# Leaving out the ScalarE guard copies on the loaded weight tiles of the shared FFN

## The diff under test

The guard copy after each up-weight load and the one after each down-weight load are left out. The matmuls then list the weight buffer with the DMA itself as its writer. Loads, buffers, matmuls and all else are as they were.

```diff
@@ up part, after the load of upg_ap[gb]
-            B.step("scalar", lambda s, gb=gb: s.copy(
-                g_guard[:].bitcast(BF16), upg_ap[gb][:, 4088:4096]),
-                reads=[b_upg[gb]], writes=[b_upg[gb], b_gsink_s])
@@ down part, after the load of dng_ap[ob]
-            B.step("scalar", lambda s, ob=ob: s.copy(
-                g_guard[:].bitcast(BF16), dng_ap[ob][:, 4088:4096]),
-                reads=[b_dng[ob]], writes=[b_dng[ob], b_gsink_s])
```

## The program it belongs to

```python
x = x + attn(layernorm(x), ...)
# ffn(xf = layernorm(x)):
lat = xf @ fc1_w.T
out_e = relu2(lat @ w1[e].T) @ w2[e].T          # for each expert e, weighted into comb
routed = comb @ fc2_w.T
shared = relu2(xf @ up_w.T) @ down_w.T          # up_w: 4096 x 1024, down_w: 1024 x 4096
x = x + routed + shared                         # relu2(x) = max(x, 0) ** 2
```

## The kernel as it stood

| what | value |
|---|---|
| median time (2 runs) | 1969.12 us (1968.54 to 1969.7) |
| the profiled execution's own time | 1967.78 us |
| its span on the slowest core | 1966.1 us (cores 1946.0 to 1966.1) |
| TensorE matmul busy | 1348.1 us (69%) |
| VectorE busy | 613.4 us (31%) |
| ScalarE busy | 432.4 us (22%) |
| chain that ended last | PE 59%, DVE 16%, issue 10%, DMA 8%, ACT 6% |
| granted TensorE clock, 1500 to 1550 us (an up part) | 1.00 of full speed |
| granted TensorE clock, 1550 to 1600 us (a down part) | 0.97 |
| DMA, from 1350 us on | mean 128 GB/s on this core |

### One profiled run, no edit

The page is one execution under the profiler, slowest core; times in us unless marked ns, Lnnn a source line. Parts: engine busy times, 40 slices in busy tenths (PEclk is TensorE's granted clock), DMA queues, the critical chain, the costliest instruction groups (busy, mean ns, idle before and its releaser), DMA issues.

```text
span 1966.1 us, 17923 instructions; the slowest of 8 cores (1946.0 to 1966.1 us)
## 1 busy us (share of the span) xinstructions
PE 1348.1 (69%) x5606; PEld 596.1 (30%) x5713; DVE 613.4 (31%) x963; ACT 432.4 (22%) x777; POOL 47.1 (2%) x59
## 2 busy tenths in 40 slices
PE   2521798993004966922378888888788888888877
PEld 1300343441001434400133333333333333333333
DVE  2265101117783010446314656652001101100200
ACT  1511111001215542021135233223002102201301
POOL 0000000001100010000000000000000000000000
PEclk9855898996556986955589889989898998998998
DMA  3202302657930046220002121114553562554553
GB/s 91 87 0 32 54 1 35 97 83 86 98 30 22 1 72 164 88 84 0 0 1 27 28 33 23 22 44 145 119 132 118 141 159 102 134 128 128 150 125 90
DMA packets 137612, 146.20 MB, mean 74 GB/s; under 512 B 38322, under 2 KB 121650, under 8 KB 136498
## 3 DMA queue, kind: packets, MB, share of 16 engines
q1 hardware_dynamic: 71296, 83.92, 15.9%
q0 software_dynamic: 58736, 44.06, 15.2%
q10 hardware_dynamic: 7490, 17.07, 2.7%
HBM read 163.90 MB, written 33.55 MB: 100 GB/s over the span
## 4 chain that ended last, share of the span: by engine, by line
PE 59%; DVE 16%; issue 10%; DMA 8%; ACT 6%; ACTq 1%; DVEq 1%; POOLq 0%; SPq 0%
PE pbank L1083 12%; PE pbank L1122 10%; PE pbank L501 8%; PE pbank L496 8%; PE pbank L1012 6%; DVE P L990 3%; PE pbank L1145 2%; PE pbank L699 2%; DVE P L414 2%; DVE P L418 2%; DMA P<-x 2%; PE pbank L1115 2%; DVE P L567 2%; PE pbank L974 2%; DVE P L997 1%
## 5 line engine op out<-in xcount | busy, mean ns | idle before, releaser
L496 PE MATMUL pbank<-P,PW 128*128 128x512 bf16 x738 | 287.4, 389 | 199.2 <-ACT P L614 147.5
L501 PE MATMUL pbank<-P,PW 128*128 128x512 bf16 x768 | 297.7, 388 | 1.6
L1083 PE MATMUL pbank<-P,PW 128*128 128x512 bf16 x1001 | 229.6, 385 | 35.6 <-ACT g_guard L1073 34.5
L496 PEld LDWEIGHTS pbank<-P,PW 128*128 128x128 bf16 x768 | 76.5, 100 | 296.8 <-issue 211.1
L1083 PEld LDWEIGHTS pbank<-P,PW 128*128 128x128 bf16 x1024 | 99.3, 99 | 165.1 <-issue 54.6
L1095 DVE TENSOR_TENSOR P<-P 128x512 bf16<-128x512 bf16 x128 | 54.4, 425 | 260.9 <-ACT P L1092 224.6
L1012 PE MATMUL pbank<-P,PW 128*128 128x512 bf16 x501 | 119.2, 398 | 18.6 <-DVE P L997 18.1
L974 PE MATMUL pbank<-P,PW 128*128 128x512 bf16 x502 | 126.7, 415 | 0.9 <-issue 0.4
L1092 ACT ACTIVATE P<-pbank 128x512 bf16<-128x512 f32 x128 | 76.4, 597 | 204.0 <-PE pbank L1083 204.0
L1122 PE MATMUL pbank<-P,PW 128*128 128x512 bf16 x504 | 118.4, 392 | 0.6 <-issue 0.2
L370 PE MATMUL pbank<-P,c_ones128b 128*128 128x512 bf16 x62 | 27.1, 609 | 132.5 <-DVE P L358 132.0
(11 more groups left out here) (121 smaller groups left out, 1136.3 us busy)
## 6 DMA issues: line engine op xcount, KB each, us to landing
PW<-upTb_d SPq DMA_DIRECT2D x32, 1024.0 KB, 5.5
P<-x SPq DMA_DIRECT2D x8, 1024.0 KB, 4.9
upTb_d<-upT POOLq DMA_DIRECT2D x8, 1024.0 KB, 10.3
downTb_d<-downTr POOLq DMA_DIRECT2D x8, 1024.0 KB, 10.6
P<-x SPq DMA_DIRECT2D x16, 512.0 KB, 4.9
x_d<-P ACTq DMA_DIRECT2D x8, 1024.0 KB, 5.2
P<-x_d ACTq DMA_DIRECT2D x32, 256.0 KB, 6.4
out<-P POOLq DMA_DIRECT2D x16, 512.0 KB, 2.9
```

The costliest lines, as they stand in the source:

```text
L496: last = t.matmul(pb[bi][:], wB[:, c * 1024 + e * 128: c * 1024 + (e + 1) * 128], cur, start=(c == 0), stop=False)
L501: last = t.matmul(pb[bi][:], wA[:, c * 1024 + e * 128: c * 1024 + (e + 1) * 128], sh, start=False, stop=(c == NCH - 1))
L1083: last = t.matmul(pb[bk][:], upg_ap[gb][:, (dd * 4 + l) * 128: (dd * 4 + l + 1) * 128], y2_c[dd][:, tb * 512:(tb + 1) * 512], start=(dd == ...
```

## Expected

In the shared FFN TensorE sets the pace and its matmul groups wait for guard copies. Savings of 34 us (up) and 35 us (down) sum to 69 us, or 1900 us; 3 us given back makes 1903 us, range 1892 to 1922 us.

## Timing with the edit

New time over old: 0.9602, so faster.

With the guard copies left out the kernel took 1896.0 us (median), and 1886.08 us at the lowest, against 1970.72 us before: a ratio of 0.9602, interval 0.9581 to 0.9624, or about 78 us less. It is clearly faster. The medians are over all executions; the ratios here leave out those in which the cores of one die ran at a lower clock than the others.

What follows compares the result with a forecast made beforehand.

Steps and rivals of the forecast that it cites:

- The guards of the up part: Shared FFN, up part: guards queued behind the previous group's Relu idle TensorE 1.08 us per group; 34 of 34.5 us go.
- the 49.1 us that TensorE idled before the down steps: Shared FFN, down part: 35 us go, about 14 stay, as every second step waits about 0.6 us for its load.
- the last square: First down step of a block: still waits some 1.4 us for the last Relu and square.
- The granted clock: Shared FFN, up and down parts: clock already near full, so nothing added for it.
- 3 us were given back: Loads overlap more as eight cores read faster: 3 us taken off the 69 us gain.
- The rival ending: Down loads stretch to about 10 us, up loads past 7.07 us; about 1940 us, within 2%, chance 0.07.

## Review

### Why the prediction was right, and by what it fell short

The forecast was 1903 us in a range of 1892 to 1922 us, faster by over 2%; the median is 1896.0 us. Direction, cause and range held, the range only just: the ratio of 0.9602 on the 1969.12 us of before is 1891 us. Some 78 us went where 66 were forecast. The main cause of the outcome: matmuls waited for a ScalarE copy that stood, in an in-order queue, behind work which itself waited for TensorE, so nearly every load boundary put TensorE, ScalarE and (in the down part) VectorE in series. With the same copies made by GpSimd the shared FFN took 569.3 us against 639.3 before and 560.4 without them. With the copies of the down part on ScalarE but the residual loads' issue taken out of their way, the down parts took 266.8 us, as without copies, against 303.7.

- The guards of the up part were forecast to cost 34.5 us, of which 34 would go. With the up guards alone put back the stage took 40.0 us more. The step was right in cause and short by 6 us in size. The term was taken from the idle column, and that counts a gap from the modelled end of the last matmul, which is 0.379 us after its start, while running matmuls follow each other every 0.216 us. A group began every 8.15 us before and needs 6.91 us in an unbroken stretch, so a restart cost 1.24 us and not the 1.08 us of the column, 38 us for 31 of them. The Trainium skill says in "Perfetto Trace Analysis", section "Tensor Engine Instruction (MATMUL, LD_WEIGHTS)", that the end of a matmul is estimated from its size and not observed; the two periods agree with that, and the periods are what to count by. The same section of the Trainium skill calls ScalarE's execution queue strictly first in, first out, which is how the guard behaves in every row here.
- Of the 49.1 us that TensorE idled before the down steps about 14 were forecast to stay, the loads' landing being the new limit on every second step. The kind of wait is right, the regularity less so: in the first down part after the change the eight steps wait 1.70, 0, 0.76, 0.34, 0, 0, 0 and 1.07 us, all but the first put down to the transfers; with the up guards back alone they wait 1.85, 0, 1.26, 0, 1.50, 0, 0 and 1.41 us. 17.8 us stayed, 11.2 of them put down to the loads, whose landing lengthened from 8.3 to 8.5 us in the median, and 6.5 to the last square, 1.6 to 1.7 us a block and not 1.4. In idle time 31 us went and not 35, and 28 us if core 1 is read in both kernels.
- The granted clock was called near full in these parts, and nothing was added for it. This is the step that failed. The mean of a 50 us stretch on core 0 (0.97) hid a fall in its first 10 us, which read 0.83. In the kernel before, the first down step of a block came after a stall of 2.5 to 3.0 us and then ran slow in all 32 cases (8 cores, 4 blocks): on core 1 its 32 matmuls took 8.35 us in the first block instead of 7.07. After the change the stall was 1.6 to 1.7 us and none of the 32 ran slow. With the down guards alone put back 16 of 32 did, with the up guards alone none. Busy time of TensorE in this stage fell from 541.2 to 524.9 us on core 1 for the same matmuls. By groups, 10.2 of these 16.3 us are in the down part's matmuls (the shared ones of one buffer from 120.0 to 113.1 us, the routed ones from 36.1 to 32.8), which is the clock; 5.8 us are in the up part's (232.9 to 227.1), and of those most are no clock but its restarts, each of which counts 0.16 us more of busy time.
- 3 us were given back for loads that would slow each other. The landings did lengthen, but by little, and that is within the 17.8 us above.

So on core 1 about 61 us came from idle time and 16 from busy time, 77 us in its windows over the stage, where the forecast had 69 from idle time alone and took 3 back. Two misses partly cancel: idle time gave 8 us less than that, and busy time 16 us that the forecast had not counted, so part of the nearness is luck. The rival ending, in which the transfers stretch until the waits come back, did not happen: median landings grew by 0.1 to 0.7 us (up) and 0.2 us (down), and only 0.7 us of idle time stayed before the up groups.

The share of the clock can be estimated from the down steps' own lengths: beyond 7.93 us each they took 8.8 us a core in the kernel before (mean of cores 0, 1, 3 and 5) and next to nothing after. That is about 9 of the 36 us by which the down parts shrank. It stays an estimate, as no run held the stalls and changed the clock alone. Open too is why a stall of one length lowered the clock each time in the kernel before and a third of the time with the down guards alone.

### What to carry to other kernels

An instruction's own 0.19 us says nothing of its price: look at what stands ahead of it in its engine's queue and what that waits for, as a wait on a busy engine's queue is a wait on all that the queue waits for, the issue of a DMA included. If a guard or copy must stay, move it, or the issue that blocks it, to an engine whose queue is free: here the first brought 70 of the 78.9 us, the second the whole of the down part's. Price a stall on TensorE by the period of the group with and without it, not by the idle column, and read the clock of the first few microseconds behind the longest stall, not of the stage.

### What was not expected of the hardware

With the down guards alone put back, one stall of 2.81 us, after 51.96 us of unbroken matmuls at full speed, was followed by TensorE's lower clock level for part of the next 10 us (0.83 granted). Some 30 stalls of 1.08 us, one every 8.15 us, left it at full speed, and so did single stalls of 1.60 to 1.85 us ahead of the first down steps, in every case. On core 0 of the run with the 2.81 us a stall of 2.81 us was followed by a step of 7.07 us, so a stall of that length does not always bring it. But the stalls of 1.08 us told at the next longer one: a stall of 2.53 to 2.56 us ahead of a first down step was followed by a slow step in 24 of 24 cases in the kernel before, whose up part has the stalls of 1.08 us, and in 6 of 19 with the down guards alone, whose up part has not (one execution each, 8 cores). And cores that load about 14% faster than before (147 for 129 GB/s on core 1) stretched the median 1 MB transfer by only 0.1 to 0.7 us.
